# A nine-batch-deep sort and expansion pipeline with PSUM groups interleaved one by one, in a two-layer graph kernel

### What does this kernel compute?

```python
feat = relu(einsum('nd,ohdk->ohnk', feat_in, W) + b[:, :, None, :])
att_n = _leaky(einsum('hnk,hk->hn', feat_nei, a_neigh))
edge_w = (att_s[:, row] + att_n[:, col]) * adj_vals
msgs = edge_w[..., None] * feat_nei[:, col, :]
agg = vmap(lambda m: segment_sum(m, row, num_segments=N))(msgs)
...
edge_index = jnp.stack([src, dst])
x = _layernorm(x + _L0_gnn_ref(x, src, dst, edge_weight, ...), axis=-1)
x = _layernorm(x + _L1_gnn_ref(x, edge_index, ...), axis=-1)
```

### Which lines change?

The loop gets 118 steps in place of 114, and a batch is expanded in step q + 9. On TensorE, ScalarE and VectorE the work of the batches is spread over more steps, so that a consumer stands a step behind the engine that feeds it. The `expand` and `turned` groups no longer stand together: each is followed by a group of another kind, on ScalarE as on TensorE. GpSimd issues the gather of node rows first in its step, and the edge lookups one at a time over 26 steps, not two at a time over 13. OHS gets a fourth buffer, PT four in place of two. Instructions and their shapes are unchanged. Of the lines taken away, the diff shows a few; the functions above have them all.

```diff
--- before.py
+++ after.py
...
+DEEP = 10
...
-    for j in range(NB + 6):
+    for j in range(NB + DEEP):
...
-        PT = [take(NPART - 1, COLS) for _ in range(2)]
+        OHS.append(grid(h16(take(NT * COLS // 2)), NT))
+        PT = [take(NPART - 1, COLS) for _ in range(4)]
...
@@ SyncE @@
             def sort(j):
-                if j == 20:
+                if j == 36:
                     e.wait_ge(s_A, A_LOC)
                     e.dma_start(d_loc.rearrange("(c p) n -> p c n", p=128), gD).then_inc(S("lc"), 16)
                 if j + 2 < NP:
                     loadt("a", XT0, j + 2, j + 2)
-                q = j - 2
+                q = j - 3
                 if 0 <= q < NP:
                     waitn(e, "a_gm", q + 1)
                     e.dma_start(pair(d_t, q), TS[q % 4]).then_inc(S(f"a_ts{q % 4}"), 16)
-                q = j - 5
+                q = j - 9
@@ GpSimd @@
             def sort(j):
-                q = j - 1
+                q = j - 8
...
+                    waitn(e, "s_ex", 6 * (q - 1))
+                    e.indirect_dma_start(out=FWN[q % 2], out_offset=None, in_=d_t[0:256 * (k + 1), :],
+                                         in_offset=bass.IndirectOffsetOnAxis(ap=WI[:, q:q + 1], axis=0)).then_inc(S(f"s_fw{q % 2}"), 16)
+                q = j - 9
+                if 0 <= q < NB:
+                    waitn(e, "s_pt", 2 * (q + 1))
+                    for h in range(2):
+                        waitn(e, f"s_st{q % 2}{h}", 16 * (q // 2))
+                    P = PT[q % 4]
...
+                q = j - 2
+                if 0 <= q < NB:
+                    waitn(e, "s_ts", q + 1)
+                    e.tensor_copy(CNT[0:NT, q:q + 1], TOTS[q % 2][0:NT, 0:1]).then_inc(S("s_cn"), 1)
...
+                if 0 <= j - 3 < 2 * NC:
+                    k, cc = (j - 3) // NC, (j - 3) % NC
+                    t, d = ((dstF, gD.bitcast(i32)), (srcF, gS.bitcast(i32)))[k]
...
@@ ScalarE @@
+            def upright(q, k):
+                waitn(e, "s_tr", 4 * q + k + 1)
+                waitn(e, "s_ex", 6 * (q - 1))
+                e.activation(SELT[q % 2][:, 4 * k:4 * k + 4, :], q4(PS[4 + k % 2][:, :]), ACT.Copy).then_inc(S("s_sel"), 1)
+
 
             def sort(j):
+                x, r, l, b = j - 9, j - 8, j - 1, j - 2
+                if 0 <= x < NB:
+                    evict(x, 0)
+                if 0 <= r < NB:
+                    upright(r, 0)
+                if 0 <= b < NB:
+                    waitn(e, "s_tot", b + 1)
+                    waitn(e, "s_L2", b - 1)
+                    waitn(e, "s_cn", b - 1)
+                    e.activation(TOTS[b % 2][0:NT, :], PS[b % 2][0:NT, 128:256], ACT.Copy).then_inc(S("s_ts"), 1)
+                if 0 <= x < NB:
+                    evict(x, 1)
+                if 0 <= r < NB:
+                    upright(r, 1)
+                if 0 <= l < NB:
+                    waitn(e, "s_L", l + 1)
+                    waitn(e, "s_L2", l - 1)
+                    e.activation(LB[l % 2], PS[l % 2][:, 0:NT], ACT.Copy).then_inc(S("s_lb"), 1)
+                if 0 <= x < NB:
+                    evict(x, 2)
+                if 0 <= b < NB:
+                    waitn(e, "s_L2", b + 1)
+                    waitn(e, "s_pr", b - 1)
+                    e.activation(LB2[b % 2][L], PS[b % 2][L, 256:256 + NT], ACT.Copy).then_inc(S("s_l2"), 1)
+                if 0 <= r < NB:
+                    upright(r, 2)
+                if 0 <= x < NB:
+                    evict(x, 3)
+                if 0 <= r < NB:
+                    upright(r, 3)
+                if 0 <= x < NB:
+                    evict(x, 4)
+                q = j - 6
+                    waitn(e, "s_id", 3 * (q - 3))
+                    e.activation(PT[q % 4], v[:, 1:NPART, :], ACT.Copy).then_inc(S("s_pt"), 1)
+                if 0 <= x < NB:
+                    evict(x, 5)
...
@@ TensorE @@
             def sort(j):
+                x, r, l, b, f, q = j - 9, j - 8, j - 1, j - 2, j - 4, j - 6
+                if 0 <= x < NB:
+                    waitn(e, f"s_fw{x % 2}", 16 * (x // 2 + 1))
+                    waitn(e, "s_sel", 4 * (x + 1))
+                    expand(x, 0)
+                if 0 <= r < NB:
+                    waitn(e, "s_od", r + 1)
+                    turned(r, 0)
+                if 0 <= b < NB:
+                    waitn(e, "s_lb", b + 1)
+                    waitn(e, "s_ts", b - 1)
+                    e.matmul(PS[b % 2][0:NT, 128:256], LB[b % 2], sel, start=True, stop=True).then_inc(S("s_tot"), 1)
+                if 0 <= x < NB:
+                    expand(x, 1)
+                if 0 <= r < NB:
+                    turned(r, 1)
+                if 0 <= l < NB:
+                    waitn(e, "s_l2", l - 1)
+                    waitn(e, "s_oh", l + 1)
                     for cc in range(COLS):
+                        m = e.matmul(PS[l % 2][:, 0:NT], utb[L, :], OHS[l % 4][L, cc, :], start=(cc == 0), stop=(cc == COLS - 1))
                     m.then_inc(S("s_L"), 1)
+                if 0 <= x < NB:
+                    expand(x, 2)
+                if 0 <= b < NB:
+                    waitn(e, "s_ts", b + 1)
+                    waitn(e, "s_l2", b - 1)
+                    v = PS[b % 2][:, 256:256 + NT]
+                    e.matmul(v, TOTS[b % 2][0:NT, :], utb[0:NT, 0:NT], start=True, stop=False)
+                    e.matmul(v, id16, LB[b % 2], start=False, stop=True).then_inc(S("s_L2"), 1)
+                if 0 <= r < NB:
+                    turned(r, 2)
                 if j < NP:
                     waitn(e, "a_re", j)
+                    waitn(e, "s_pt", 2 * (j - 6))
                     waitn(e, f"a_xt{j % 4}", 16 * (j // 4 + 1))
+                    for h in range(2):
+                        m = half(PS[3][:, 256 + h * 128:256 + (h + 1) * 128], XT0[j % 4], h, 128, 0)
                     m.then_inc(S("a_mm"), 1)
+                if 0 <= x < NB:
+                    expand(x, 3)
+                if 0 <= f < NB:
+                    waitn(e, "s_rk", f)
+                    waitn(e, "s_eq", f + 1)
+                    waitn(e, "s_pr", f + 1)
+                    o = grid(PS[2][:, 0:7 * COLS], 7)
+                    e.matmul(o, id16[L, :], EQ[f % 2][L, :, 0:7], start=True, stop=False)
+                    e.matmul(o, id16[L, :], EQ[f % 2][L, :, 7:14], start=False, stop=False)
+                    e.matmul(o[:, :, 0:1], id16[L, :], EQ[f % 2][L, :, 14:15], start=False, stop=False)
+                    for k in range(NT // 7):
+                        m = e.matmul(o, id16[L, :], PR[f % 2][L, :, 7 * k:7 * k + 7], start=False, stop=(k == NT // 7 - 1))
+                    m.then_inc(S("s_F"), 1)
+                if 0 <= r < NB:
+                    turned(r, 3)
+                if 0 <= x < NB:
+                    expand(x, 4)
                 if 0 <= q < NB:
                     waitn(e, "a_re", min(j + 1, NP))
                     waitn(e, "s_pt", 2 * q)
                         m = e.matmul(PS[3][:, 0:NPART * COLS], OHR[q % 2][L, cc, :], VAL[q % 2][L, cc, :],
                                      start=(cc == 0), stop=(cc == COLS - 1))
                     m.then_inc(S("s_pl"), 1)
+                if 0 <= x < NB:
+                    expand(x, 5)
...
@@ VectorE @@
             def sort(j):
+                if j == 32:
                     edges_in()
+                q, w, d, k = j - 5, j - 3, j - 7, j - 1
                 if 0 <= q < NB:
                     waitn(e, "s_F", q + 1)
                     waitn(e, "s_c", q)
                     e.tensor_reduce(RKP[L], grid(PS[2][L, 0:7 * COLS], 7), AX.X, ALU.add).then_inc(S("s_rk"), 1)
+                if j < NB:
+                    waitn(e, "s_L", j - 3)
+                    waitn(e, "s_pr", j - 3)
+                    e.tensor_tensor(twos(OHS[j % 4][L]), iotaH[L, :].rearrange("p (n t) -> p n t", t=2).unsqueeze(1).to_broadcast(b49),
+                                    tfp[L, j * COLS:(j + 1) * COLS, :].unsqueeze(2).to_broadcast(b49), ALU.is_equal).then_inc(S("s_oh"), 1)
+                if 0 <= q < NB:
                     waitn(e, "s_rk", q + 1)
                     e.tensor_scalar(U1[L], RKP[L], -0.5 * (COLS - 1), M16, ALU.add, ALU.add).then_inc(S("s_u"), 1)
+                if 0 <= w < NB:
+                    waitn(e, "s_F", w - 1)
+                    waitn(e, "s_oh", w + 1)
+                    waitn(e, "s_l2", w + 1)
+                    e.tensor_tensor(PR[w % 2][L], OHS[w % 4][L], LB2[w % 2][L, :].unsqueeze(1).to_broadcast([LANES, COLS, NT]), ALU.mult)\
+                     .then_inc(S("s_pr"), 1)
+                if 0 <= q < NB:
                     waitn(e, "s_u", q + 1)
                     waitn(e, "s_or", q)
                     e.tensor_scalar(QD[L], u, -M16, None, ALU.add).then_inc(S("s_q"), 1)
                     waitn(e, "s_oc", q)
                     e.scalar_tensor_tensor(CD[L], u, -M16, RKP[L].unsqueeze(2).to_broadcast(b2), ALU.add, ALU.subtract).then_inc(S("s_c"), 1)
+                if 0 <= d < NB:
```

(131 more changed lines are left out.)

### What did one profiled run look like?

The page is one execution under the profiler, slowest core; times in us unless marked ns, Lnnn a source line. Parts: engine busy times, 40 slices in busy tenths (PEclk is TensorE's granted clock), DMA queues, the critical chain, the costliest instruction groups (busy, mean ns, idle before and its releaser), DMA issues.

```text
span 5065.1 us, 90452 instructions
## 1 busy us (share of the span) xinstructions
PE 4135.5 (82%) x29127; PEld 3506.6 (69%) x29127; DVE 3759.0 (74%) x9096; ACT 2249.6 (44%) x5260; POOL 2648.8 (52%) x2914
## 2 busy tenths in 40 slices
PE   3888888887999999999976777777777777777776
PEld 3777778877888888888855665656555565666555
DVE  7666677767999999999955666666666666666666
ACT  3555566662111111111124555555555555555554
POOL 3533344444444444444426666666666666666663
PEclk9999999999999999999997889889898988888988
DMA  4444333334555555555534555555555555555554
GB/s 124 153 148 138 132 131 130 131 131 149 163 156 160 163 155 163 159 156 164 154 119 133 152 153 152 152 146 156 154 149 152 154 150 152 151 151 153 153 149 102
DMA packets 374985, 746.08 MB, mean 147 GB/s; under 512 B 59379, under 2 KB 214845, under 8 KB 374489
## 3 DMA queue, kind: packets, MB, share of 16 engines
q0 software_dynamic: 113952, 357.63, 25.9%
q1 hardware_dynamic: 260569, 382.64, 22.9%
HBM read 548.22 MB, written 193.43 MB: 146 GB/s over the span
## 4 chain that ended last, share of the span: by engine, by line
PE 42%; DVE 32%; issue 11%; another core or an unknown queue 8%; ACT 4%; DVEq 2%; DMA 1%; POOL 1%; SPq 0%; ACTq 0%; POOLq 0%
DVE scr L1591 11%; PE ps L1231 10%; PE ps L1242 9%; PE ps L1061 8%; DVE big L1724 6%; DVE arena L1734 3%; ACT scr L901 2%; DVE scr L1587 2%; PE ps L1191 2%; PE ps L1109 2%; PE ps L1208 2%; DVE arena L1587 2%; PE ps L1128 2%; PE ps L1086 2%
## 5 line engine op out<-in xcount | busy, mean ns | idle before, releaser
L755 POOL DMA_INDIRECT arena<-d_p,tabs x1628 | 1573.5, 967 | 857.9 <-issue 461.5
L1231 PE MATMUL ps<-arena 128*128 128x256 f32 x3256 | 952.6, 434 | 348.8 <-DVE big L1724 241.5
L1242 PE MATMUL ps<-big,scr 128*128 x3256 | 867.7, 408 | 241.0 <-DVE arena L1734 196.1
L1231 PEld LDWEIGHTS ps<-arena 128*128 128x128 f32 x3256 | 665.1, 214 | 574.3 <-ACT arena L1019 242.4
L1734 DVE TENSOR_TENSOR arena<-arena,ps 128x512 f32<-128x512 f32 x814 | 531.7, 683 | 665.2 <-remote 401.5
L1242 PEld LDWEIGHTS ps<-big,scr 128*128 128x128 f32 x3256 | 662.6, 207 | 387.9 <-issue 284.2
L1019 ACT ACTIVATE arena<-arena 128x1024 f32<-128x1024 f32 x407 | 430.0, 1057 | 1063.4 <-DVE arena L1734 893.6
L741 POOL DMA_INDIRECT arena<-d_m,scr x392 | 436.4, 1113 | 813.0 <-PE ps L1209 765.1
L1724 DVE SCALAR_TENSOR_TENSOR big<-big,tabs,ps 128x256 f32 x1628 | 774.2, 476 | 99.5 <-DVE big L1724 45.2
L1208 PE MATMUL ps<-arena,scr 128*128 128x128 f32 x3920 | 796.8, 285 | 57.3 <-DVE scr L1591 52.3
L1208 PEld LDWEIGHTS ps<-arena,scr 128*128 128x128 f32 x3920 | 595.3, 192 | 96.6 <-DVE scr L1591 70.6
(11 more groups left out here) (275 smaller groups left out, 6025.4 us busy)
## 6 DMA issues: line engine op xcount, KB each, us to landing
arena<-d_loc SPq DMA_DIRECT2D x407, 256.0 KB
d_m<-arena SPq DMA_DIRECT2D x108, 603.0 KB
d_m<-arena SPq DMA_DIRECT2D x108, 469.0 KB, 2.8
arena<-d_p,tabs POOLq DMA_INDIRECT x1628
arena<-in_xT_dram SPq DMA_DIRECT2D x96, 256.0 KB
d_xp<-arena SPq DMA_DIRECT2D x49, 256.0 KB
arena<-d_xp SPq DMA_DIRECT2D x49, 256.0 KB
d_x<-arena SPq DMA_DIRECT2D x49, 256.0 KB
```

The source lines that it names most:

```text
L755: e.indirect_dma_start(out=G1[j % 8][:, k, :], out_offset=None, in_=d_p, in_offset=bass.IndirectOffsetOnAxis(ap=tabS[:, j, k:k + 1], axis= ...
L1231: m = e.matmul(turn(H, AB)[:, k * 256:k * 256 + 256], OH1[(j - 2) % 4][:, 2 * h + k, :], G1[(j - 2) % 8][:, 2 * h + k, :], start=True, sto ...
L1242: m = e.matmul(turn(H, QB)[:, k * 256:k * 256 + 256], OT1[j % 2][:, 2 * h + k, :], big[:, ts[2 * h + k] + 1, :], start=True, stop=True)
```

### What were the times without the change?

| | us |
|---|---|
| median of 3 executions | 5070.56 (5066.5 to 5071.18) |
| the profiled execution: its time, its span | 5066.68, 5065.1 |
| TensorE matmul busy in the span | 4135.5 (82%) |
| VectorE busy | 3759.0 (74%) |
| GpSimd busy | 2648.8 (52%) |
| ScalarE busy | 2249.6 (44%) |

### Did it help?

New time over old: 0.9587, so faster.

The kernel after takes 4859.25 us (4854.4 to 4866.71), the kernel before 5070.07 us in the same comparison: ratio 0.9587, 95% interval 0.9577 to 0.9598, which is 211 us less. The profiled execution has a span of 4856.8 us against 5065.1, so 208.3 us less. The last expansion begins at 958.7 us in place of 1164.0 us: 205.3 of the 208.3 us come from the sort.

The account below looks back on a forecast made before the run. The prediction took the tensor engine to be the busiest in the sorting stage, with its waits recoverable: 5070 - 148 (waits removed) + 18 (four more steps) = 4940 us, range 4880 to 5000.

Parts of the forecast that it names:

- Which waits: Sorting stage: TensorE's waits before the first expansion, between transposes and, in early steps, for the relu should nearly all go.
- the price of a wait: Sort steps: matmul idle time counted as recoverable, 1.1 us for 59 late steps and 1.7 us for 49 early, 148 us.
- The fill: Sort pipeline: four more steps fill and drain it, estimated at half a late step each, adding 18 us.
- No other engine took over: Late sort steps: VectorE works 6.5 us a step against TensorE's 7.8, so no other engine becomes the limit.
- The rival: Sort: in-order queues wait for one another, no idle time recovered, four full steps added, about 5110 us; chance of slower 0.08.

### Why was the prediction wrong: right cause, waits priced too low?

The main cause of the gain is that TensorE no longer waits for ScalarE in the sort; the stage is now bound by TensorE's own work, with no idle matmul time between 250 and 900 us. The sort's last expansion starts 205.3 us earlier (958.7 us against 1164.0) out of 208.3 us of the whole span.

**Which waits.** The forecast named three: the transposes, which wait for the ScalarE copies that free their two PSUM banks; the first expansion, which waits for the last copied selection matrix; the placing matmul, which waits for the relu. That was right. (For the expansion the profile names no releaser; the timeline below shows its weight loads start at 811.02 us, just after the fourth copy ends, at 808.77 + 2.17 = 810.94.) Runs in which the waits came back show their price. With the four transpose groups together in mid-step, a step is 1.07 us longer than after. With them together at the step's end, so that the expansion waits too, it is 1.88 us longer, and the kernel takes 0.9989 of the time before. With the projection put back ahead of the placing matmul, the early steps are 0.51 us longer. Added up, these are 1.88 us for a late step and 1.88 + 0.51 = 2.39 us for an early one, though no run put all three back at once; the change as a whole gave 1.70 and 2.20 us. The difference of 0.18 us in a late step is the price of the finer order. Counted from the start of each group to the start of the next one, the 32 expansion matmuls of a late step take 1.43 + 1.42 + 0.95 = 3.79 us before, where they stand in three rows, 3.90 us after, in five, and 3.98 us with the transposes at the step's end, in six.

**The step that failed: the price of a wait.** The forecast took the idle time ahead of the matmuls as what can be won, 1.3 us in a late step and 1.8 in an early one, and cut it to 1.1 and 1.7 us, for 65 + 83 = 148 us. Measured were 1.70 us in 59 steps and 2.20 us in 49, 100 + 108 = 208 us. The rows of matmuls overlap: in a run of transposes the next one starts long before the row of the last one ends. So the first part of every wait is hidden under a matmul that counts as busy. The timeline before shows it at one step's transposes and the expansion behind them (start, duration, engine, group, idle time before it and what ended it):

```profile
808.25 0.48 PEld L1067 LDWEIGHTS ps<-big 128*128 128x128 bf16 x8
...
808.29 0.61 PE L1067 MATMUL ps<-big 128*128 128x128 bf16 x8
...
808.77 2.17 ACT L901 ACTIVATE scr<-ps 128x512 f32<-128x512 f32 x4
...
809.42 0.23 PEld L1067 LDWEIGHTS ps<-big 128*128 128x128 bf16 x4 [0.70 <-ACT scr L901]
809.43 0.88 PE L1067 MATMUL ps<-big 128*128 128x128 bf16 x8 [0.53 <-ACT scr L901]
...
809.91 0.23 PEld L1067 LDWEIGHTS ps<-big 128*128 128x128 bf16 x4 [0.26 <-ACT scr L901]
...
811.02 1.42 PEld L1061 LDWEIGHTS ps<-arena,scr 128*128 128x128 f32 x12 [0.80 <-issue]
811.05 1.59 PE L1061 MATMUL ps<-arena,scr 128*128 128x132 f32 x12 [0.68 <-issue]
```

Eight transposes take 0.61 us, one alone 0.22 (the mean of the group), so they start (0.61 - 0.22) / 7 = 0.056 us apart, and the engine was free for a ninth at 808.74 us. The next came at 809.43: 0.69 us lost, where the matmul row shows 0.53 and the weight-load row 0.70. The wait behind four more transposes, 0.26 us on the weight-load row, is nearly lost on the matmul rows: between 700 and 1000 us the transposes have 10.7 + 9.8 = 20.5 us of matmul idle time in 33 steps, 0.62 us a step, which leaves 0.09 us for it beside the 0.53. In the kernel after the same transposes stand alone, with an expansion behind them at once:

```profile
702.37 0.26 PEld L1081 LDWEIGHTS ps<-big 128*128 128x128 bf16 x4
702.41 0.39 PE L1081 MATMUL ps<-big 128*128 128x128 bf16 x4
...
702.59 0.75 PEld L1075 LDWEIGHTS ps<-arena,scr 128*128 128x128 f32 x6
702.64 0.89 PE L1075 MATMUL ps<-arena,scr 128*128 128x132 f32 x6
```

The expansion starts at 702.64 us, while the row of the transposes, 702.41 + 0.39, still runs to 702.80.

Counted from start to start, the whole gain comes out. In a late step the sixteen transposes hold TensorE for 1.86 us before and 0.90 us after, and the one counting matmul between them and the expansion holds it for 0.90 and 0.06 us: 0.96 + 0.84 = 1.80 us of waits, where the matmul rows show 1.30 and the weight-load rows 1.76. Less the 0.11 us that the finer order adds to the expansion this is 1.69 us, and 1.70 were measured. In an early step the relu's wait adds 0.61 us, and the finer order takes 0.16 us in the expansion and 0.06 in the projection: 1.80 + 0.61 - 0.22 = 2.19 us, and 2.20 were measured.

The Trainium skill's page "Perfetto Trace Analysis", section "Identifying the Most-Contended Engine", says that the matmuls' busy share is a poor measure of how far TensorE is from its limit, because pipelined instructions look smaller in the trace, and that the share of the peak FLOP rate and the weight loads' busy share should be used instead. The late steps agree: of 9.09 us the matmuls were busy 214.53 / 250, or 7.80 us, the weight loads 200.59 / 250, or 7.29 us, and the step became 7.40 us. In the early steps the truth lies between: 9.36 us by the matmuls, 8.42 by the weight loads, 9.00 measured.

The weight loads' idle time was close to the price of every wait, within 0.06 us a step. For the transposes alone it was 1.10 us, and the step grew by 1.07; for the transposes and the expansion 1.80 us, and the waits cost 1.80 from start to start. For the relu it was 0.67 us: with that wait back, the placing matmul starts 0.763 us after the projection's last one, against 0.155 us to the next matmul without the wait, so the wait costs 0.61 us. The step grew by 0.51 us only, because in that order the projection's and the expansion's matmuls take 0.10 us less from start to start than in the kernel after.

**The fill.** The forecast charged 18 us for four more steps. The first expansion does start later, at 109.7 us against 97.1, but the first steps became faster as well: the first six distances between rank reductions are 5.84 to 7.12 us, against 6.93 to 12.64 before. Of the 208 us of the step lengths all but 3 us are won at the last expansion (205.3). And the shallower pipeline of the run with VectorE's old program, three steps fewer, did not end earlier: its last expansion starts at 960.4 us against 958.7. So a deeper pipeline cost almost nothing here.

**No other engine took over.** The forecast held VectorE's 6.5 us of work a step to be out of the way; it was. VectorE waits for TensorE in the kernel after (30.0 us in 27 steps), and with its old program and order of hand-overs, the groups interleaved and the transposes a step later, the ratio to before is 0.9591 (0.9575 to 0.9607), the same as with the whole change, 0.9587 (0.9577 to 0.9598). The deeper hand-overs between VectorE and TensorE, the larger part of the diff, are not what made the kernel faster. GpSimd's new order and the added buffers stayed in that run, but also in the one with the transposes together at the step's end, which took 0.9989 of the time before; by themselves they bring nothing either.

**The rival.** That the finer order would make the queues wait for each other and only add steps was ruled out by the trace: no wait of TensorE is left between 250 and 900 us. What the finer order does cost is the 0.11 us a late step of the expansion's matmuls.

### What carries over to other kernels?

Price a wait of TensorE from start to start: the distance from the last matmul ahead of the wait to the first one behind it, less the distance at which such matmuls follow each other without a wait. The matmuls' idle time is below that price and can hide most of a short wait; the weight loads' idle time was within 0.06 us a step of it here. Where several groups share two PSUM banks, as the transposes did here at 1.07 us a step, put a group of another kind between any two of them, on TensorE and on the engine that empties the banks; and look at which engine ends the waits before deepening the hand-overs of another.

### What was not expected of the hardware?

Switching between groups of different matmuls had a price: a row of twelve expansion matmuls holds TensorE for 1.42 us and two groups of six for 1.46 to 1.48, and the 32 of a late step take 0.19 us more in six places (3.98 us) than in three (3.79). Why is not shown.

And the kernel before took 5070.07 us on one chip and 5093.3 us on another, while late steps in the same order took 7.40 us on both (the kernel after on the first, the one with the projection put back on the second). The traces show the difference behind the sort: from the start of the last expansion to the end, the two kernels on the first chip took 3901.1 and 3898.1 us and the four on the second 3923.7 to 3929.9. What makes those stages slower there stays open.
